# Masking in attention: a minimum on VectorE behind the exponential in place of a matmul on TensorE ahead of it

## The chip, the cores and the metric

The kernel runs on the 8 cores of one Trainium2 chip. Each core has its own engines: TensorE (PE in the rows, PEld for its weight loads), VectorE (DVE), ScalarE (ACT), GpSimd (POOL) and SyncE, which issues most transfers. The metric is the device time of the slowest core in microseconds. Cores do not talk to each other: two of them share one batch of four, each with every second query, and every core reads the weights of the feed-forward part in full.

## The reference

Cut to what matters (16 heads of 32, 512 queries, 1601 keys, batch 4; the queries are also the residual):

```
x = x + tanh(g_xattn) * attention(layernorm(x), ctx, ctx)
x = x + tanh(g_ffn)  * ffn(layernorm(x), w_gate, w_up, w_down)

scores = q @ k.T / sqrt(32)
causal = ki <= qi + (1601 - 512)
scores = where(causal, scores, -10000.0)
attention = softmax(scores) @ v

h = silu(x @ w_gate) * (x @ w_up)        # 2048 wide
h = h where it is one of the 2 largest of its 4 neighbours, else 0
ffn = h @ w_down
```

All in float32. The mask cuts a diagonal band through the last 512 keys; a masked key gets weight zero.

## The kernel before, in words

A core has 256 queries. It works on heads in pairs: heads 0 and 1 (pair 0) run one after the other while keys still arrive, then pairs 1 to 7 run in the loop that this document is about, and the feed-forward part follows. A pair's keys are cut into 13 tiles of 128 (0 to 12, the last one 65 rows). For each tile TensorE makes the scores transposed, keys on partitions and queries along the free axis, both heads side by side in one PSUM bank (`score`, L1128); ScalarE takes the exponential into `probs`, a ring of six buffers in SBUF (L736); TensorE multiplies `probs` with the values, which carry a column of ones for the denominator (`values`, L1149, two instructions for each head and tile).

The exponential needs the row maximum ahead of it. So TensorE also makes the scores of a later pair the other way round, in chunks of up to 512 keys in three PSUM banks `ps_max` (`score_max`, L1054), and VectorE reads each chunk's maximum (`read_max`, L820, or L817 where the mask has to be added), joins them (`join_max`, L828), and TensorE turns them into a row (`max_row`, L1063) that goes with the queries into the scores.

The five steps of a pair are written out in `PAIR_STEPS`: tiles 0 to 2, 3 to 5, 6 to 8, 9 and 10, 11 and 12. In each step TensorE's queue has the scores of the step's tiles, then the band matmuls of those tiles that need one, two chunks, the value products of the step before, and the other chunks. `CHUNKS_AT` puts 4, 3, 3, 0 and 4 chunks into the steps. VectorE's queue follows the same steps: in step 1 `add_attention` (L846, L848, L853) puts the result of the pair before into `x_sb`, in step 2 there are statistics (L860), in step 3 the joining. Each engine works its queue in this order; semaphores hold a step until its operand is there. A chunk's matmul waits until VectorE has read the chunk three before it (`max_read`), since it takes that bank.

The tiles 8 to 12 cross the mask's edge (`HIDING`). Each has a band of 31, 64, 64, 64 and 33 queries for each head in which part of the keys is hidden. Before, `hide` (L1138) adds -1e30 there by one more matmul into the same bank: the identity times `band_b`, in bf16. The scores' signal `s_ready` comes from it.

Beside this, ScalarE and GpSimd split float32 operands into a rounded part and a rest: ScalarE rounds (L619, L599, L691), GpSimd subtracts (k_stack L399, kT_lo L510, the weights' rests L503), 128x512 or more in one instruction. In pairs 2 to 7 four such weight parts are done a pair, behind the exponentials of tiles 3, 5, 7 and 9 (`EARLY`).

Of the kernel before, what the change touches and what calls it, by code (L numbers as in the profile page):

```python
# [46 lines left out]
def build(nc, SK, x, k3, kT, v, consts, g_xattn, g_ffn, w_gate, w_up, w_down, out):  # L47
# [19 lines left out]
    def key_rows(kt):  # L67
        return KLAST if kt == KT - 1 else P
# [76 lines left out]
    with ExitStack() as es, ExitStack() as attention, ExitStack() as ffn:  # L145
# [59 lines left out]
        band_b = att_sb("band_b", [P, 2, BAND], BF16)  # L205
        hidden_out = att_sb("hidden_out", [P, MASK_W])
# [88 lines left out]
        exp_done = sem("exp_done")  # L295
        pv_done = sem("pv_done")
# [199 lines left out]
        def _(pool):  # L496
# [29 lines left out]
            pool.tensor_tensor(merge[:, :], ident[:, 0:VW], ident[:, 64:64 + VW], ALU.add)  # L526
            pool.tensor_copy(band_b[:, :, :], band_sb.unsqueeze(1).to_broadcast([P, 2, BAND])).then_inc(masks_ready, 1)
# [261 lines left out]
        def _(dve):  # L789
# [212 lines left out]
        def _(pe):  # L1002
# [113 lines left out]
            def score(u, kt):  # L1116
# [8 lines left out]
                for hh in range(2):  # L1125
# [3 lines left out]
                                     q_stack[:, h, q0:], start=hh == 0, stop=hh == 1 and kt not in HIDING)  # L1129
                if kt not in HIDING:  # L1130
                    last.then_inc(s_ready, 1)

            def hide(u, kt):

                K = key_rows(kt)
                i0, c0, w = band(kt)
                bank = score_bank(u, kt)[0:K, :].rearrange("p (h q) -> p h q", h=2)
                pe.matmul(bank[:, :, i0:i0 + w], ident_b[:, 0:K], band_b[:, :, c0:c0 + w], start=False, stop=True  # L1138
                          ).then_inc(s_ready, 1)

# [77 lines left out]
            for u in range(1, PAIRS):  # L1218
                for step, tiles in enumerate(PAIR_STEPS):
# [166 lines left out]
```

## Time and profile before

| | |
|---|---|
| median of 3 runs | 206.93 us (206.74 to 210.47) |
| the profiled execution | 209.65 us, span of its slowest core 207.9 us |
| spans of the eight cores | 203.7 to 207.9 us |
| pairs 1 to 7 on the slowest core | about 42.8 to 130.1 us of the span |
| busy: TensorE, weight loads | 200.0 us (96%), 144.7 us (70%) |
| busy: VectorE, ScalarE, GpSimd | 127.8 us (61%), 129.8 us (62%), 79.7 us (38%) |

An engine's busy time is the sum of its instructions' spans with overlaps counted once; TensorE's are pipelined, so being busy doesn't mean that it works at its peak. A row of a timeline has the start in the span, how long the group lasts, the engine, line, operation, output<-input with their shapes, how many, and in brackets the idle time of the engine ahead of it with the one that ended it.

### The profile page before, as it was taken

To read this page: it belongs to the slowest core of one execution; us is meant where nothing else is said; L and a number is where in the kernel's file an instruction comes from. 1 tells how busy PE (TensorE), PEld (TensorE's weight loads), DVE (VectorE), ACT (ScalarE), POOL (GpSimd) and SP (SyncE) were. 2 spreads that over 40 slices of the span, in tenths; PEclk is the share of its full clock that TensorE was granted. 3 is DMA by queue.
4 is the path that set the end of the run, shared out by engine and by line. 5 is a ranking of instruction groups with operands and counts; after the bars stand their busy time and mean duration, and the time that the engine had idled before them with its cause. 6 is when DMAs were issued, how large, how long until landed. Compare 5 with 4: busy or idle time off the path is not lost.

```text
span 207.9 us, 3832 instructions; the slowest of 8 cores (203.7 to 207.9 us)
## 1 busy us (share of the span) xinstructions
PE 200.0 (96%) x1420; PEld 144.7 (70%) x1420; DVE 127.8 (61%) x333; ACT 129.8 (62%) x263; POOL 79.7 (38%) x66
## 2 busy tenths in 40 slices
PE   5999999979999999999999999899999999999994
PEld 1454555646675766757667576389999999988884
DVE  3745877746584875848958520755593396486732
ACT  2079968685786696866758787067576916963200
POOL 8199878386755078450724527000101100110000
PEclk9999999979999999999999999999999999999999
DMA  7899976889479799986600000720598997299002
GB/s 165 223 221 344 229 144 124 223 253 293 180 152 222 185 357 268 216 227 224 257 3 0 0 3 0 287 121 0 131 277 262 279 311 161 25 195 184 2 0 101
DMA packets 7898, 35.58 MB, mean 171 GB/s; under 512 B 1468, under 2 KB 2876, under 8 KB 5704
## 3 DMA queue, kind: packets, MB, share of 16 engines
q1 hardware_dynamic: 6584, 29.58, 49.6%
q0 software_dynamic: 720, 5.24, 12.8%
q10 hardware_dynamic: 576, 0.53, 0.9%
q8 instruction: 11, 0.18, 0.3%
q14 instruction: 7, 0.06, 0.1%
HBM read 28.69 MB, written 0.52 MB: 141 GB/s over the span
## 4 chain that ended last, share of the span: by engine, by line
PE 77%; DMA 8%; SPq 4%; DVE 4%; POOL 3%; issue 2%; ACT 1%; ACTq 0%; POOLq 0%
PE ps_o L1149 19%; PE ps_max L1276 11%; PE ps_s L1276 11%; PE ps_max L1054 11%; PE ps_o L1293 10%; PE ps_s L1128 9%; DMA k_raw<-k 8%; SPq L456 4%; POOL k_stack L399 3%; PE ps_o L1063 1%; PE ps_max L1128 1%; PE ps_s L1138 1%; DVE xn L571 1%; PE ps_s L1293 1%; PE ps_o L1166 1%
## 5 line engine op out<-in xcount | busy, mean ns | idle before, releaser
L820 DVE TENSOR_REDUCE max_part<-ps_max 128x1 f32<-128x512 f32 (+1 forms) x80 | 49.6, 644 | 17.5 <-PE ps_max L1054 16.9
L736 ACT ACTIVATE probs<-ps_s 128x512 f32<-128x512 f32 (+4 forms) x85 | 42.8, 533 | 19.6 <-PE ps_s L1128 13.4
L1054 PE MATMUL ps_max<-k_stack,q_stack 96*128 96x512 f32 (+2 forms) x112 | 41.3, 418 | 0.2
L1149 PE MATMUL ps_o<-probs,v_ones 128*33 128x256 f32 (+4 forms) x364 | 41.3, 359 | 0.0
L399 POOL TENSOR_TENSOR k_stack<-k_raw,k_stack 32x512 fp32r<-32x512 f32 (+4 forms) x25 | 31.4, 1275 | 13.9 <-ACT k_stack L619 13.7
L1149 PEld LDWEIGHTS ps_o<-probs,v_ones 128*33 128x33 f32 (+1 forms) x364 | 18.2, 112 | 16.2 <-ACT probs L736 3.6
L1054 PEld LDWEIGHTS ps_max<-k_stack,q_stack 96*128 96x128 f32 x112 | 19.3, 191 | 14.0 <-issue 5.9
L503 POOL TENSOR_TENSOR w_early_lo<-w_early_raw,w_early_hi 128x512 fp32r<-128x512 f32 x16 | 20.3, 1278 | 18.6 <-ACT w_early_hi L691 18.6
L1128 PE MATMUL ps_s<-q_stack,k_stack 97*128 97x256 f32 (+4 forms) x170 | 24.7, 275 | 1.4 <-ACT probs L736 1.4
L1128 PEld LDWEIGHTS ps_s<-q_stack,k_stack 97*128 97x128 f32 (+1 forms) x170 | 22.8, 185 | 3.7 <-ACT probs L736 1.6
L691 ACT ACTIVATE w_early_hi<-w_early_raw 128x512 fp32r<-128x512 f32 x32 | 20.0, 626 | 0.8 <-DMA w_early_raw<-w_down 0.8
L619 ACT ACTIVATE k_stack<-k_raw 96x512 fp32r<-96x512 f32 (+4 forms) x25 | 15.3, 624 | 8.0 <-DMA k_raw<-k 8.0
L1173 PE MATMUL ps_o<-warm 128*128 128x512 bf16 x53 | 15.8, 428 | 2.3 <-DVE ps_o L792 2.3
L817 DVE CUSTOM_DVE_ANT_0 hidden_out<-ps_max,consts_sb 128x322 f32<-128x322 f32 (+1 forms) x32 | 14.5, 454 | 4.5 <-PE ps_max L1054 4.1
L540 POOL DMA_DIRECT2D w_early_lo<-w_down x4 | 3.4, 862 | 34.1 <-ACT w_early_lo L694 34.1
L503 POOL TENSOR_TENSOR w_mid_lo<-w_mid_raw,w_mid_hi 128x512 fp32r<-128x512 f32 x8 | 10.2, 1278 | 12.8 <-ACT w_mid_hi L691 12.8
L1173 PEld LDWEIGHTS ps_o<-warm 128*128 128x128 bf16 x53 | 5.5, 107 | 10.0 <-issue 4.0
L846 DVE RECIPROCAL den_inv<-ps_o 128x4 f32<-128x4 f32 x8 | 1.5, 183 | 17.6 <-PE ps_o L1166 15.0
L1293 PE MATMUL ps_o<-w_early_lo,kept_hi 128*128 128x512 f32 (+1 forms) x32 | 12.0, 376 | 0.0
L1293 PE MATMUL ps_o<-w_early_hi,kept_hi 128*128 128x512 f32 (+1 forms) x32 | 12.0, 376 | 0.0
L1293 PE MATMUL ps_o<-w_early_hi,kept_lo 128*128 128x512 f32 (+1 forms) x32 | 12.0, 376 | 0.0
L971 DVE SCALAR_TENSOR_TENSOR silu<-silu,ps_max 128x512 f32<-128x512 f32 x8 | 5.5, 686 | 8.5 <-ACT silu L771 8.5
(168 smaller groups left out, 408.4 us busy)
## 6 DMA issues: line engine op xcount, KB each, us to landing
k_raw<-k SPq DMA_DIRECT2D x8, 600.8 KB, 10.5
w_early_raw<-w_down SPq DMA_DIRECT2D x4, 1024.0 KB, 11.9
w_early_lo<-w_down POOLq DMA_DIRECT2D x4, 1024.0 KB, 10.6
v_ones<-v SPq DMA_DIRECT2D x4, 858.0 KB, 13.1
k_stack<-kT_hi SPq DMA_DIRECT2D x16, 200.2 KB, 4.8
w_early_raw<-w_gate SPq DMA_DIRECT2D x2, 1024.0 KB, 12.1
w_early_raw<-w_up SPq DMA_DIRECT2D x2, 1024.0 KB, 15.5
kT_raw<-kT SPq DMA_DIRECT2D x2, 801.0 KB, 8.1
```

The source lines that it names most:

```text
L399: eng.tensor_tensor(lo, k3_raw[2 * HD:3 * HD, r % 2, hh, a:b], lo.bitcast(F32), ALU.subtract).then_inc(k3_lo_ready, 1)
L503: pool.tensor_tensor(lo[:, s], w_raw(q)[:, s], hi[:, s].bitcast(F32), ALU.subtract).then_inc(w_lo_pool, 1)
L619: act.activation(k_stack[0:3 * HD, 2 * r + hh, a:b], k3_raw[:, r % 2, hh, a:b], ACT.Copy).then_inc(k3_hi_ready, 1)
L691: act.activation(hi[:, s], w_raw(q)[:, s], ACT.Copy).then_inc(w_hi_ready, 1)
L736: act.activation(probs[0:K, e % P_RING, :, q0:SQ], score_bank(u, kt)[0:K, :].rearrange("p (h q) -> p h q", h=2)[:, :, q0:SQ], ACT.Exp, sca ...
L820: dve.tensor_reduce(part, bank[:, 0:w], AX.X, ALU.max).then_inc(max_read, 1)
L1054: pe.matmul(bank[:, 0:w], q_stack[0:3 * HD, 2 * u + hh, P * t:P * t + P], k_stack[0:3 * HD, slot(2 * u + hh), a:a + w], start=True, stop=T ...
L1128: last = pe.matmul(bank[0:K, SQ * hh + q0:SQ * hh + SQ], k_stack[:, slot(h), P * kt:P * kt + K], q_stack[:, h, q0:], start=hh == 0, stop=h ...
L1149: last = pe.matmul(unit_bank(u)[64 * hh:64 * hh + VW, q0:SQ], v_ones[0:K, g % 2, kt, 2 * (u % 2) + hh, 0:VW], probs[0:K, e % P_RING, hh, q ...
L1173: pe.matmul(bank[:, :], warm[:, 0:P], warm[:, :], start=True, stop=True)
L1276: last = pe.matmul(bank[n % 2][:, SQ * mm:SQ * mm + SQ], w[:, c, 2 * d + mm, :], xx[:, c, :], start=mm == 0 and c == 0 and k == 0, stop=mm ...
L1293: last = pe.matmul(bank[:, 0:b - a], x[:, j, m, P * t:P * t + P], w[:, m, a:b], start=j == first and m == 0 and k == 0, stop=j == JB - 1 a ...
```

## The change

`hide` and its call go; the last score matmul of every tile signals `s_ready`. GpSimd makes one more constant at the start, `most`, a [128, 64] tile with 0 where the band hides and 3e38 elsewhere. A new function on VectorE, `cut`, takes, for each tile of `HIDING`, the minimum of `probs` and `most` over the band of both heads, in place, once the exponential is done, and signals `cut_done`; `values` waits for that instead of `exp_done` at these tiles. VectorE's queue has the cuts of a step's tiles at the start of the next step. Pair 0, which has its own code, keeps its band matmuls.

```diff
+            pool.tensor_scalar(most[:, :], band_sb, -1.0, 3e38, ALU.is_ge, ALU.mult)
             pool.tensor_copy(band_b[:, :, :], band_sb.unsqueeze(1).to_broadcast([P, 2, BAND])).then_inc(masks_ready, 1)
...
+            def cut(u, tiles):
+
+                for kt in tiles:
+                    if kt in HIDING:
+                        e, K = exp_of(u, kt), key_rows(kt)
+                        i0, c0, w = band(kt)
+                        dve.wait_ge(exp_done, e + 1)
+                        p = probs[0:K, e % P_RING, :, i0:i0 + w]
+                        dve.tensor_tensor(p, p, most[0:K, c0:c0 + w].unsqueeze(1).to_broadcast([K, 2, w]), ALU.min
+                                          ).then_inc(cut_done, 1)
...
             for u in range(1, PAIRS):
                 for step in range(len(PAIR_STEPS)):
+                    if step > 0:
+                        cut(u, PAIR_STEPS[step - 1])
+                    elif u > 1:
+                        cut(u - 1, PAIR_STEPS[-1])
                     if step == JOIN_STEP and u + 1 < PAIRS:
                         join_max(u + 1)
...
+            cut(PAIRS - 1, PAIR_STEPS[-1])
             add_attention(PAIRS - 1)
...
-                                     q_stack[:, h, q0:], start=hh == 0, stop=hh == 1 and kt not in HIDING)
-                if kt not in HIDING:
-                    last.then_inc(s_ready, 1)
-
-            def hide(u, kt):
-
-                K = key_rows(kt)
-                i0, c0, w = band(kt)
-                bank = score_bank(u, kt)[0:K, :].rearrange("p (h q) -> p h q", h=2)
-                pe.matmul(bank[:, :, i0:i0 + w], ident_b[:, 0:K], band_b[:, :, c0:c0 + w], start=False, stop=True
-                          ).then_inc(s_ready, 1)
+                                     q_stack[:, h, q0:], start=hh == 0, stop=hh == 1)
+                last.then_inc(s_ready, 1)
...
-                pe.wait_ge(exp_done, e + 1)
+                if kt in HIDING:
+                    pe.wait_ge(cut_done, cut_of(u, kt) + 1)
+                else:
+                    pe.wait_ge(exp_done, e + 1)
...
-                    for kt in tiles:
-                        if kt in HIDING:
-                            hide(u, kt)
```

VectorE's queue from the joining in step 3 through step 4 into the next pair's step 0, before (L820 and L817 are the reads of chunks; a row that ends in xN stands for N alike):

```order
L828 TENSOR_REDUCE neg_max<-max_part 128x2 [waits row_ready,max_read]
L828 TENSOR_REDUCE neg_max<-max_part 128x2
L820 TENSOR_REDUCE max_part<-ps_max 128x1 [waits max_scored] x2
L817 ISA hidden_out,max_part<-ps_max,consts_sb 128x322 [waits max_scored]
L817 ISA max_part 128x1
L820 TENSOR_REDUCE max_part<-ps_max 128x1 [waits max_scored] x3
L817 ISA hidden_out,max_part<-ps_max,consts_sb 128x256 [waits max_scored]
```

The same place in the changed kernel, whose lines have moved (L871 is the cut, L827 and L824 the reads, L835 the joining):

```order
L871 TENSOR_TENSOR probs<-probs,most 128x2x31 [waits exp_done]
L835 TENSOR_REDUCE neg_max<-max_part 128x2 [waits row_ready,max_read]
L835 TENSOR_REDUCE neg_max<-max_part 128x2
L871 TENSOR_TENSOR probs<-probs,most 128x2x64 [waits exp_done] x2
L827 TENSOR_REDUCE max_part<-ps_max 128x1 [waits max_scored] x2
L824 ISA hidden_out,max_part<-ps_max,consts_sb 128x322 [waits max_scored]
L824 ISA max_part 128x1
L827 TENSOR_REDUCE max_part<-ps_max 128x1 [waits max_scored]
L871 TENSOR_TENSOR probs<-probs,most 128x2x64 [waits exp_done]
L871 TENSOR_TENSOR probs<-probs,most 65x2x33 [waits exp_done]
L827 TENSOR_REDUCE max_part<-ps_max 128x1 [waits max_scored] x2
L824 ISA hidden_out,max_part<-ps_max,consts_sb 128x256 [waits max_scored]
```

The cut of tile 8 stands ahead of the joining, those of 9 and 10 ahead of step 4's four reads, and those of 11 and 12 between these and the four reads of the next step 0.

TensorE's queue in step 4, before (L1128 scores, L1138 band, L1054 chunks, L1149 values of tiles 9 and 10):

```order
L1128 MATMUL ps_s<-q_stack,k_stack 65x34 [waits exp_done]
L1128 MATMUL ps_s<-q_stack,k_stack 65x34
L1138 MATMUL ps_s<-band_b,ident_b 128x2x64
L1138 MATMUL ps_s<-band_b,ident_b 65x2x33
L1054 MATMUL ps_max<-k_stack,q_stack 128x512 [waits max_read,stack_loaded11]
L1054 MATMUL ps_max<-k_stack,q_stack 128x512 [waits max_read]
L1149 MATMUL ps_o<-probs,v_ones 33x225 [waits exp_done]
```

and in the changed kernel (L1152, L1078, L1167):

```order
L1152 MATMUL ps_s<-q_stack,k_stack 65x34 [waits exp_done]
L1152 MATMUL ps_s<-q_stack,k_stack 65x34
L1078 MATMUL ps_max<-k_stack,q_stack 128x512 [waits max_read,stack_loaded11]
L1078 MATMUL ps_max<-k_stack,q_stack 128x512 [waits max_read]
L1167 MATMUL ps_o<-probs,v_ones 33x225 [waits cut_done]
```

The two band matmuls are gone, and the values wait for VectorE where they waited for ScalarE.

## Rows read from the trace of the kernel before

**Rows 1.** The page: the chain that ended last, share of the span by engine and by line.
```profile
PE 77%; DMA 8%; SPq 4%; DVE 4%; POOL 3%; issue 2%; ACT 1%; ACTq 0%; POOLq 0%
PE ps_o L1149 19%; PE ps_max L1276 11%; PE ps_s L1276 11%; PE ps_max L1054 11%; PE ps_o L1293 10%; PE ps_s L1128 9%; DMA k_raw<-k 8%; SPq L456 4%; POOL k_stack L399 3%; PE ps_o L1063 1%; PE ps_max L1128 1%; PE ps_s L1138 1%; DVE xn L571 1%; PE ps_s L1293 1%; PE ps_o L1166 1%
```

**Rows 2.** Busy time by stretch: PE, PEld, DVE, ACT, POOL, then clock, DMA share, GB/s.
```profile
100.00:110.00 10.00, 10.00 (x83) 6.50 (x81) 6.99 (x20) 6.14 (x14) 4.00 (x4) 1.00 0.20 82
```

**Rows 3.** Timeline of TensorE, pair 5: each band group and its follower.
```profile
101.09 0.20 PE L1138 MATMUL ps_s<-band_b,ident_b 128*128 128x62 bf16 x1
101.13 0.67 PE L1054 MATMUL ps_max<-k_stack,q_stack 96*128 96x512 f32 x2
...
103.79 0.29 PE L1138 MATMUL ps_s<-band_b,ident_b 128*128 128x128 bf16 x2
104.01 0.41 PE L1149 MATMUL ps_o<-probs,v_ones 128*33 128x256 f32 x2
...
106.11 0.26 PE L1138 MATMUL ps_s<-band_b,ident_b 128*128 128x128 bf16 x2
106.21 0.48 PE L1054 MATMUL ps_max<-k_stack,q_stack 96*128 96x512 f32 x1
```

**Rows 4.** Timeline of VectorE, step 4 of pair 5 into pair 6: reads of chunks.
```profile
106.73 1.29 DVE L820 TENSOR_REDUCE max_part<-ps_max 128x1 f32<-128x512 f32 x2 [2.46 <-PE ps_max L1054]
...
108.50 1.84 DVE L820 TENSOR_REDUCE max_part<-ps_max 128x1 f32<-128x512 f32 x3
```

**Rows 5.** Timeline of TensorE, step 0 of pair 6: values of tiles 11 and 12, weights of chunk h.
```profile
109.29 0.43 PE L1149 MATMUL ps_o<-probs,v_ones 128*33 128x97 f32 x8
...
110.00 0.19 PEld L1054 LDWEIGHTS ps_max<-k_stack,q_stack 96*128 96x128 f32 x1 [0.16 <-DVE max_part L820]
```

**Rows 6.** Groups by form, busy us, mean ns; and one line's ns min/median/max.
```profile
L848 DVE TENSOR_TENSOR att<-ps_o,den_inv 128x128 f32<-128x128 f32 x8 | 2.3, 292 | 0.3
```
```profile
L853 DVE SCALAR_TENSOR_TENSOR x_sb<-att,tanhs,x_sb x8: 352/821/1051, 45.2 to 131.5; 128x128 f32<-128x128 f32 x8
```

**Rows 7.** Timeline, step 1 of pair 5: a subtraction on GpSimd and VectorE's L853.
```profile
98.89 1.28 POOL L503 TENSOR_TENSOR w_early_lo<-w_early_raw,w_early_hi 128x512 fp32r<-128x512 f32 x1 [5.50 <-ACT w_early_hi L691]
...
99.27 1.05 DVE L853 SCALAR_TENSOR_TENSOR x_sb<-att,tanhs,x_sb 128x128 f32<-128x128 f32 x1
```

**Rows 8.** Timeline, pair 1 into pair 2: GpSimd's subtractions, reads of d, e, f.
```profile
53.63 3.77 POOL L510 TENSOR_TENSOR kT_lo<-kT_raw,kT_hi 128x1024 fp32r<-128x1024 f32 x2 [1.34 <-ACT kT_hi L599]
...
56.17 1.84 DVE L820 TENSOR_REDUCE max_part<-ps_max 128x1 f32<-128x512 f32 x3
```

**Rows 9.** Timeline, pair 3, steps 3 and 4: GpSimd, read of a, values of 9, 10.
```profile
77.44 4.98 POOL L503 TENSOR_TENSOR w_early_lo<-w_early_raw,w_early_hi 128x512 fp32r<-128x512 f32 x4
...
80.58 1.29 DVE L820 TENSOR_REDUCE max_part<-ps_max 128x1 f32<-128x512 f32 x2 [2.45 <-PE ps_max L1054]
80.71 0.85 PE L1149 MATMUL ps_o<-probs,v_ones 128*33 128x225 f32 x8
```

**Rows 10.** Timeline, pair 7: GpSimd, exponential of tile 8, last value products.
```profile
126.36 0.67 ACT L736 ACTIVATE probs<-ps_s 128x512 f32<-128x512 f32 x1
126.61 1.28 POOL L503 TENSOR_TENSOR w_mid_lo<-w_mid_raw,w_mid_hi 128x512 fp32r<-128x512 f32 x1 [0.21 <-ACT w_mid_hi L691]
...
128.21 1.27 POOL L503 TENSOR_TENSOR w_mid_lo<-w_mid_raw,w_mid_hi 128x512 fp32r<-128x512 f32 x1 [0.32 <-ACT w_mid_hi L691]
...
129.00 1.08 PE L1149 MATMUL ps_o<-probs,v_ones 128*33 128x225 f32 x16
```

**Rows 11.** Busy time by stretch of core 1, ahead of the pairs' steady part.
```profile
42.00:44.00 2.00, 1.23 (x10) 1.19 (x10) 0.06 (x1) 2.00 (x6) 1.68 (x2) 1.00 0.82 266
44.00:46.00 2.00, 2.00 (x12) 1.21 (x13) 1.28 (x4) 1.88 (x5) 2.00 (x3) 0.53 0.98 282
46.00:48.00 2.00, 2.00 (x12) 0.90 (x9) 0.82 (x4) 0.00 (x0) 1.60 (x2) 0.62 1.00 262
```

**Rows 12.** Timeline of GpSimd at the start: the smallest constant.
```profile
18.87 0.25 POOL L526 TENSOR_TENSOR merge<-consts_sb 128x33 f32<-128x33 f32 x1
```

More of the change, by code:

```diff
@@ L205, in build @@
         band_b = att_sb("band_b", [P, 2, BAND], BF16)
+        most = att_sb("most", [P, BAND])
         hidden_out = att_sb("hidden_out", [P, MASK_W])
@@ L295, in build @@
         exp_done = sem("exp_done")
+        cut_done = sem("cut_done")
         pv_done = sem("pv_done")
@@ L345, in exp_of, with cut_of @@
             return ALONE * len(STEPS) + KT * (u - 1) + kt
+        def cut_of(u, kt):
+            return len(HIDING) * (u - 1) + HIDING.index(kt)
         def exp_alone(hh, step):
@@ L898, in _ @@
             dve.wait_ge(tanh_ready, 1)
+            dve.wait_ge(masks_ready, 1)
             for u in range(1, PAIRS):
                 for step in range(len(PAIR_STEPS)):
+                    if step > 0:
+                        cut(u, PAIR_STEPS[step - 1])
+                    elif u > 1:
+                        cut(u - 1, PAIR_STEPS[-1])
                     if step == JOIN_STEP and u + 1 < PAIRS:
```

## The prediction

> **What bounds the kernel now.** First the chain of waits [rows 1]: 77% of the span is TensorE, and its largest lines are the value products (L1149), the chunk products for the row maxima (L1054) and the scores (L1128). Then the stretch of pair 5 and its neighbours by engine [rows 2]: TensorE is busy without a gap at full clock, VectorE 7.0 and ScalarE 6.1 of 10 us. So a matmul removed from a pair is time gained, as long as the operands of the next one are there. What has to be asked is whether VectorE, with 3 us free in 10, has them free at the right moment.
>
> Starts of successive TensorE groups show what a band matmul takes [rows 3]: in pair 5 the one of tile 8 starts at 101.09 and its follower at 101.13, 0.04 us; those of tiles 9 and 10 at 103.79 and 104.01, 0.22; those of 11 and 12 at 106.11 and 106.21, 0.10. That is 0.36 us in a pair. (The durations in these rows, 0.2 us and more, are latency and overlap the next matmul.)
>
> VectorE at the seam of two pairs [rows 4, 5]: it is idle for 2.46 us, because step 3 has no chunk, and from 106.73 it reads eight chunks back to back, four of step 4 (I call them a to d) and four of the next step 0 (e to h). Row 108.50 holds the reads of d, e and f: 1.84 us for three, each 0.685 long, so they start 0.58 apart; e is read from 109.08 to 109.77. TensorE's matmul of h needs the bank of e, and its weight load comes at 110.00, 0.23 behind that end, after a short idle time whose releaser is VectorE. **So VectorE's chain from a to e already sets when h can go**, and the value products of tiles 11 and 12, at 109.29, come right behind the end of d's read (108.50 + 0.685 = 109.19).
>
> **The change, term by term.**
>
> *Removed: 35 band matmuls.* Pairs 1 to 6: 6 x 0.36 = 2.2 us of TensorE, all on the path. In pair 7 they are in the net term below. Scores also become ready up to 0.3 us earlier for tiles 9 and 10, since they no longer stand behind the band; ScalarE's exponentials start earlier by that, which buys nothing by itself as TensorE is the bound, but gives the cuts slack.
>
> The page "VectorE: DVE Perf Modes" of the Trainium skill, in its section on the TRN2 errata, gives a matmul as the larger of 60 and 6 plus its columns, in cycles: 68, three times 134 and 72 for the five of a pair, my estimate 0.23 us at 2.4 GHz. By it the first six pairs give back 1.4 instead of 2.2 us and the result would be 0.8 us longer (rival 3 below is this case). The sum goes by the rows, since starts contain whatever else the band costs the queue.
>
> *Added: 35 cuts on VectorE.* No row shows a minimum of two SBUF tensors. The nearest is the product of L848, 128 elements a partition as in a cut, 0.292 us [rows 6]; its follower on VectorE can start some 0.08 to 0.1 us before its end, as the reads do (0.685 long, 0.58 to 0.6 apart). I take 0.21 us of VectorE a cut, 0.29 until the result is there, and 0.2 until another engine has seen it. Bounds: 0.14 (if a narrow one counts by its width) and 0.352, the undisturbed L853. Five of them add 1.1 us to a pair of 13 us: VectorE is not full.
>
> *Where they lie.* The cut of tile 8 comes behind step 2's reads, in front of the maxima's joining: that has over a microsecond until TensorE asks for the row. Tiles 9 and 10 fall into the 2.46 us in which VectorE is idle. Tiles 11 and 12 stand between d's and e's read, in the middle of the chain. Values of 12 then wait for the end of d (109.19), two cuts (0.42) and the 0.2 us of the signal; e, and with it h, are 0.42 us later. Nothing behind h gives it back in that pair, since TensorE had no gap. This meets five seams, 1-2 to 5-6 (pair 7 has no maxima to read): 5 x 0.42 = 2.1 us. Bounds 1.4 and 3.5 from the bounds of a cut. So an ordinary pair gets 0.36 back and pays 0.42.
>
> *What the cuts meet on GpSimd.* L853 takes 0.352 us in some pairs and 1.051 in others [rows 6], and the long ones are those that GpSimd's subtraction overlaps: L853 starts at 99.27, GpSimd's began at 98.89 and ends at 100.17, and L853 ends 0.15 behind it [rows 7]. L853 reads two SBUF tensors, as a cut does; L848, just ahead of it and in the same subtraction, has one input in PSUM, and its eight have a mean of 0.292. The Trainium skill, "SBUF — State Buffer", section "Who interferes with whom", says that a VectorE instruction with two SBUF inputs and a GpSimd one that reads SBUF lock each other out, the later one waiting for the whole of the first; the trace agrees, 1.051 against 0.352 us. From the rows, then, a cut that comes during such a subtraction ends 0.15 us behind it.
> - Pair 1: kT_lo's two subtractions occupy GpSimd from 53.63 to 57.40, while d's read ends at about 56.85 [rows 8]. The cuts of 11 and 12 are held, about 0.6 us more.
> - Pair 3: GpSimd runs four subtractions without a gap, 77.44 to 82.42 [rows 9]. The three cuts of tiles 8, 9 and 10 get in at their seams, 78.7, 79.9 and 81.2. The read of a (80.58) goes to 81.3, and the values of tile 10, due about 0.4 us after 80.71, wait until 81.5. About 0.7 us more.
> - Pairs 2, 4, 5, 6: the cut of tile 10 is held by the fourth subtraction (in pair 5 from 105.2 to 106.5, some 0.3 earlier after the change), but a is read from 106.4 on: hidden, just, and taken as nothing. If GpSimd began 0.3 us later than I think, each of the four would cost 0.3.
> - Pair 7: nothing covers here. Tile 8's exponential ends at 127.03, the cut is held to 127.9, its values at about 127.96 wait 0.3. Tile 10's is held by the subtraction of 128.21 to 129.48, and behind it come the cuts of 11 and 12, seen by TensorE at 130.1 to 130.3, where the last value product now ends at 130.08 [rows 10]. With the band's matmuls gone, net +0.3 us.
>
> *One GpSimd instruction more at the start,* 128x64, ahead of the masks' signal. The nearest row, 0.25 us [rows 12]; ScalarE copies the row only when an earlier rounding is done, so I take 0.05 of 0 to 0.25.
>
> **Sum**: -2.2 + 2.1 + 0.6 + 0.7 + 0.3 + 0.05 = +1.6 us. The profiled execution took 209.65 us (span 207.9), so 211.2. It is above the median, 206.93, because its slowest core had a stretch at the lower clock [rows 11]; that lies ahead of the pairs' steady part and the change doesn't touch it. The same difference on the median: **208.5 us**. With the lower bounds (1.4 at the seams, nothing held in pairs 1 and 3, no start) it is -2.2 + 1.4 + 0.3 = -0.5, or 206.4; with the upper ones (3.5 and 0.25) +3.2, or 210.1, and 1.2 more, 211.3, if the four hidden cuts of tile 10 cost 0.3 each.
>
> **Rivals.**
> 1. *The gain comes through* (slack I don't see swallows the cuts). For it: VectorE is only 70% busy, and h's idle time is short, so the reads may catch up. Against: rows 5 name VectorE as the releaser at this very matmul in each pair. If the seams cost nothing and only pairs 1, 3 and 7 pay, -2.2 + 1.6 = -0.6, 206.3; if these are covered too, 204.7, still within 2%. Chance 0.25.
> 2. *TensorE's clock falls.* Rows 11: core 1 was busy for 1.23 of 2 us before its clock stood at 0.53 for the next 2 us and near 0.6 for 2 more; a fall costs about 4 x 0.45 = 1.8 us. New gaps of 0.5 to 1 us at the seams of pairs 1 and 3 are of similar kind, if smaller. On top of the sum one fall gives 210.3, two 212.1, slower by over 2%. It decides once the held cuts of pairs 1 and 3 leave TensorE idle for about as much as in these rows. Against: those gaps are single, and the clock is full through all pairs now, with gaps of 0.2 us. Chance 0.13.
> 3. *The removal returns little*, because the time between starts that I gave to the band is the next group's own wait for its weights. For it: 0.22 in one step against 0.10 in another for two like matmuls. With a third of the gain left, -0.7 + 3.75, it is 210.0. Chance 0.12.
>
> My forecast, a small loss that hardly shows, has 0.5. A measurement of this kernel tells about 2%, 4.1 us, from no change: below 202.8 is faster, above 211.1 slower. Faster needs all of the gain and more, 0.03; slower needs a clock fall or the upper bounds together, 0.15; the rest, 0.82, is within. Range 205.2 to 211.5: it takes in rival 1 with part of its best case, rival 3, and one clock fall.
>
> **What would show it.** VectorE, L871 (the cut): 35 of them, 0.29 us where GpSimd rests, up to 1 us in pairs 3 and 7. TensorE, values of tile 11 and 12: idle time in front of them released by VectorE, about 0.4 us at seams 1-2 to 5-6. A period of 13.1 us from pair 4 to 5 as now; below 12.9 would speak for rival 1, above 13.4 for dearer cuts than I took. Pair 1 to 2 and pair 3 to 4 longer by 0.6 to 0.9. No row of granted clock below 1 behind 50 us; one would be rival 2. The forecast is wrong if a cut takes VectorE twice what L848 does, if e's read starts no later than now, or if the held cuts of pairs 1 and 3 miss GpSimd.

## The result and the profile after

The changed kernel takes 209.09 us (median of 7 runs, 208.44 to 209.52), the kernel before 207.90 (7 runs, 206.74 to 210.47). The ratio is 1.0056, with a 95% interval of 1.003 to 1.0081: 1.2 us slower (0.6 to 1.7), less than 2%. The prediction was 1.6 us slower; its 208.5 us started from a median of 206.93 for the kernel before, which the larger number of runs puts at 207.90.

From the page of the changed kernel: its span, busy times, the chain that ended last by engine, and two groups (busy us, mean ns | idle time ahead and what ended it):

```profile
span 206.8 us, 3798 instructions; the slowest of 8 cores (204.8 to 206.8 us)
PE 198.1 (96%) x1385; PEld 141.8 (69%) x1385; DVE 142.7 (69%) x368; ACT 129.3 (63%) x263; POOL 80.3 (39%) x67
PE 83%; DVE 10%; ACT 4%; issue 1%; POOL 0%; DVEq 0%; POOLq 0%
L1167 PE MATMUL ps_o<-probs,v_ones 128*33 128x256 f32 (+4 forms) x364 | 40.8, 352 | 1.5 <-DVE probs L871 1.1
L871 DVE TENSOR_TENSOR probs<-probs,most 128x128 f32<-128x128 f32 (+2 forms) x35 | 16.9, 508 | 6.3 <-ACT probs L743 5.9
```

VectorE is in the chain with 10% of the span, where it had 4% [rows 1], and the value products now wait for the cut. The 35 cuts keep VectorE busy for 16.9 us, 0.508 each on average, well over the 0.29 of L848 [rows 6]: some are held. The profiled executions are of cores with and without a fall of the clock, so I compare one thing that is free of it: the time from one pair's turn (transpose) of the attention output to the next pair's on TensorE (step 1 of each pair), as the median of the eight cores. It repeats on undisturbed cores within 0.05 us, with one exception (core 3 of run 8, 13.15 against 12.84 from pair 4 to 5).

| interval between pairs | 1-2 | 2-3 | 3-4 | 4-5 | 5-6 | 6-7 | 7 to its end | sum |
|---|---|---|---|---|---|---|---|---|
| before | 14.36 | 13.07 | 13.06 | 13.08 | 13.07 | 10.79 | 8.33 | 85.75 |
| the changed kernel | 14.89 | 13.01 | 13.78 | 13.01 | 13.01 | 10.54 | 8.48 | 86.73 |
| difference | +0.53 | -0.06 | +0.72 | -0.07 | -0.06 | -0.25 | +0.15 | +0.98 |

So 0.98 of the 1.2 us lies between these marks, and the rest is within the interval. Pairs 1 and 3 lose 1.25 us and pair 7 0.15; an ordinary pair gains 0.06, and pair 6, which has no seam to pay, 0.25.

**An ordinary seam.** Timeline of the changed kernel, pair 5 into pair 6, to be read against rows 4 and 5. The rows are, in order, the chunks a and b, the reads of a and b, the read of d, the chunks e and f, the cuts of tiles 11 and 12, the weights of their values, the reads of e and f, these values, the chunks g and h, h's weights, and the next scores:

```profile
105.09 0.71 PE L1078 MATMUL ps_max<-k_stack,q_stack 96*128 96x512 f32 x2
105.61 1.29 DVE L827 TENSOR_REDUCE max_part<-ps_max 128x1 f32<-128x512 f32 x2
...
107.38 0.69 DVE L827 TENSOR_REDUCE max_part<-ps_max 128x1 f32<-128x512 f32 x1
...
107.70 0.55 PE L1078 MATMUL ps_max<-k_stack,q_stack 96*128 96x512 f32 x2
107.98 0.42 DVE L871 TENSOR_TENSOR probs<-probs,most 128x128 f32<-128x128 f32 x2
108.31 0.31 PEld L1167 LDWEIGHTS ps_o<-probs,v_ones 128*33 128x33 f32 x8 [0.42 <-DVE probs L871]
108.32 1.08 DVE L827 TENSOR_REDUCE max_part<-ps_max 128x1 f32<-128x512 f32 x2
108.32 0.43 PE L1167 MATMUL ps_o<-probs,v_ones 128*33 128x97 f32 x8
108.67 0.89 PE L1078 MATMUL ps_max<-k_stack,q_stack 96*128 96x256 f32 x2
109.05 0.19 PEld L1078 LDWEIGHTS ps_max<-k_stack,q_stack 96*128 96x128 f32 x1 [0.19 <-DVE max_part L827]
...
109.39 0.87 PE L1152 MATMUL ps_s<-q_stack,k_stack 97*128 97x256 f32 x6
```

The same place in the kernel before, its chunks e and f, g and h, and the next scores:

```profile
108.82 0.55 PE L1054 MATMUL ps_max<-k_stack,q_stack 96*128 96x512 f32 x2
...
109.65 0.85 PE L1054 MATMUL ps_max<-k_stack,q_stack 96*128 96x256 f32 x2
...
110.33 0.87 PE L1128 MATMUL ps_s<-q_stack,k_stack 97*128 97x256 f32 x6
```

The cuts occupy VectorE from 107.98 to 108.32, 0.34 us. From e to the values it is 0.62 us on TensorE (107.70 to 108.32), before 0.47 (108.82 to 109.29), and from g to the next scores 0.72 (108.67 to 109.39) against 0.68 (109.65 to 110.33). The seam costs 0.19, not 0.42: 0.15 of it is the values' own wait, which is for the cut of tile 11 alone, as that of tile 12 ends while tile 11's values run, and 0.04 is the later read of e. The weights of h load 0.05 behind the end of e's read (108.32 + 0.685 = 109.00); in the kernel before it was 0.23 (109.77 to 110.00). There was slack of some 0.18 us in the place that I had called bound.

**The held cuts.** Timeline rows of GpSimd, VectorE and TensorE in pair 5, at the seam of pairs 1 and 2, and in pair 3:

```profile
104.05 1.27 POOL L509 TENSOR_TENSOR w_early_lo<-w_early_raw,w_early_hi 128x512 fp32r<-128x512 f32 x1 [1.15 <-ACT w_early_hi L698]
104.33 1.13 DVE L871 TENSOR_TENSOR probs<-probs,most 128x128 f32<-128x128 f32 x1 [0.56 <-ACT probs L743]
```
```profile
51.47 3.76 POOL L516 TENSOR_TENSOR kT_lo<-kT_raw,kT_hi 128x1024 fp32r<-128x1024 f32 x2 [1.23 <-ACT kT_hi L606]
...
54.51 1.00 DVE L871 TENSOR_TENSOR probs<-probs,most 128x128 f32<-128x128 f32 x2
55.43 0.43 PE L1167 MATMUL ps_o<-probs,v_ones 128*33 128x97 f32 x8 [0.66 <-DVE probs L871]
```
```profile
75.88 5.07 POOL L509 TENSOR_TENSOR w_early_lo<-w_early_raw,w_early_hi 128x512 fp32r<-128x512 f32 x4
...
76.16 1.08 DVE L871 TENSOR_TENSOR probs<-probs,most 128x62 f32<-128x62 f32 x1
...
77.29 0.63 PE L1167 MATMUL ps_o<-probs,v_ones 128*33 128x256 f32 x4 [0.17 <-DVE probs L871]
77.30 2.52 DVE L871 TENSOR_TENSOR probs<-probs,most 128x128 f32<-128x128 f32 x2
...
79.16 1.19 PE L1167 MATMUL ps_o<-probs,v_ones 128*33 128x225 f32 x8
79.74 1.27 DVE L827 TENSOR_REDUCE max_part<-ps_max 128x1 f32<-128x512 f32 x2
```

In pair 5 the cut of tile 10 takes 1.13 us and ends at 105.46, 0.14 behind GpSimd's end, and a's read starts at 105.61 as if nothing had been: hidden. In pair 1 two cuts take 1.00 and TensorE is idle 0.66 us for them. In pair 3 three cuts take 3.6 us, one GpSimd instruction each, and the read of a starts only at 79.74, behind them. The values of tile 8 wait as well (77.29). Against run 1 below, which has neither band nor cut, the steps on TensorE in pair 3 are longer by 0.36 us where tile 8's values are (76.06 to 77.85, there 74.45 to 75.88), by 0.33 where those of tiles 9 and 10 are (79.16 to 80.27, there 77.19 to 77.97) and by 0.30 ahead of those of tiles 11 and 12 (81.52 to 82.28, there 79.15 to 79.61).

### The profile page after: what moved, and what is told of

The parts are those of the page before. It is cut to its first block, busy times and chain, and to the rows that moved or that the text cites. A ratio compares the mean times of both kernels' runs of the same rounds, so it can differ in the third digit from the quotient of the medians.

```text
span 206.8 us, 3798 instructions; the slowest of 8 cores (204.8 to 206.8 us)
## 1 busy us (share of the span) xinstructions
PE 198.1 (96%) x1385; PEld 141.8 (69%) x1385; DVE 142.7 (69%) x368; ACT 129.3 (63%) x263; POOL 80.3 (39%) x67
## 4 chain that ended last, share of the span: by engine, by line
PE 83%; DVE 10%; ACT 4%; issue 1%; POOL 0%; DVEq 0%; POOLq 0%
PE ps_o L1167 16%; PE ps_max L1078 12%; PE ps_max L1291 11%; PE ps_s L1291 11%; PE ps_o L1308 10%; PE ps_s L1152 7%; PE ps_o L1191 6%; PE ps_o L1135 3%; DVE max_part L827 3%; DVE probs L871 2%; DVE hidden_out L824 2%; PE ps_s L1112 1%; ACT k_stack L626 1%; DVE xn L578 1%; PE ps_o L1087 1%
## 5 line engine op out<-in xcount | busy, mean ns | idle before, releaser
L827 DVE TENSOR_REDUCE max_part<-ps_max 128x1 f32<-128x512 f32 (+1 forms) x80 | 49.3, 642 | 5.8 <-PE ps_max L1078 4.9
L1167 PE MATMUL ps_o<-probs,v_ones 128*33 128x256 f32 (+4 forms) x364 | 40.8, 352 | 1.5 <-DVE probs L871 1.1
L1078 PE MATMUL ps_max<-k_stack,q_stack 96*128 96x512 f32 (+2 forms) x112 | 41.7, 417 | 0.1
L1167 PEld LDWEIGHTS ps_o<-probs,v_ones 128*33 128x33 f32 (+1 forms) x364 | 17.4, 110 | 18.6 <-DVE probs L871 6.7
L1078 PEld LDWEIGHTS ps_max<-k_stack,q_stack 96*128 96x128 f32 x112 | 19.4, 188 | 14.1 <-issue 6.4
L1152 PE MATMUL ps_s<-q_stack,k_stack 97*128 97x256 f32 (+4 forms) x170 | 24.7, 275 | 0.3 <-DVE max_part L827 0.3
L1152 PEld LDWEIGHTS ps_s<-q_stack,k_stack 97*128 97x128 f32 (+1 forms) x170 | 22.8, 185 | 2.5 <-issue 0.7
L871 DVE TENSOR_TENSOR probs<-probs,most 128x128 f32<-128x128 f32 (+2 forms) x35 | 16.9, 508 | 6.3 <-ACT probs L743 5.9
L1191 PE MATMUL ps_o<-warm 128*128 128x512 bf16 x53 | 16.6, 447 | 2.3 <-DVE ps_o L799 2.3
L824 DVE CUSTOM_DVE_ANT_0 hidden_out<-ps_max,consts_sb 128x322 f32<-128x322 f32 (+1 forms) x32 | 14.4, 451 | 4.5 <-PE ps_max L1078 4.1
```

The source lines that it names most:

```text
L827: dve.tensor_reduce(part, bank[:, 0:w], AX.X, ALU.max).then_inc(max_read, 1)
L871: dve.tensor_tensor(p, p, most[0:K, c0:c0 + w].unsqueeze(1).to_broadcast([K, 2, w]), ALU.min).then_inc(cut_done, 1)
L1078: pe.matmul(bank[:, 0:w], q_stack[0:3 * HD, 2 * u + hh, P * t:P * t + P], k_stack[0:3 * HD, slot(2 * u + hh), a:a + w], start=True, stop=T ...
L1152: last = pe.matmul(bank[0:K, SQ * hh + q0:SQ * hh + SQ], k_stack[:, slot(h), P * kt:P * kt + K], q_stack[:, h, q0:], start=hh == 0, stop=h ...
L1167: last = pe.matmul(unit_bank(u)[64 * hh:64 * hh + VW, q0:SQ], v_ones[0:K, g % 2, kt, 2 * (u % 2) + hh, 0:VW], probs[0:K, e % P_RING, hh, q ...
L1191: pe.matmul(bank[:, :], warm[:, 0:P], warm[:, :], start=True, stop=True)
```

## The experiments

Two accounts of the seam and of the removal stood against each other: the prediction's (B: 0.36 us back in a pair, 0.42 paid at a seam) and the one that the steps above suggest (A: 0.19 paid, and 0.25 back, which is 0.19 and the 0.06 that an ordinary pair gains). Their sums for the changed kernel differ by little, so each term had to be taken alone. The table gives each run's ratio to the kernel before (5 to 12 executions of each) and the intervals, as above.

| run | ratio, 95% interval | 1-2 | 2-3 | 3-4 | 4-5 | 5-6 | 6-7 | 7 to end | sum, against 85.75 |
|---|---|---|---|---|---|---|---|---|---|
| 1 no mask in the pairs | 0.9915 (0.9887 to 0.9943) | 14.04 | 12.83 | 12.70 | 12.84 | 12.84 | 10.55 | 8.04 | -1.91 |
| 2 band and cut | 1.0115 (1.0082 to 1.0147) | 15.01 | 13.25 | 13.78 | 13.23 | 13.25 | 10.79 | 8.63 | +2.20 |
| 3 GpSimd reads nothing | 0.9936 (0.9909 to 0.9963) | 14.30 | 12.84 | 12.90 | 12.86 | 12.83 | 10.38 | 8.11 | -1.53 |
| 4 seam's load doubled | 1.0165 (1.0142 to 1.0188) | 15.23 | 13.35 | 14.12 | 13.36 | 13.34 | 10.55 | 8.73 | +2.93 |
| 5 cut 8 to 10 | 0.9990 (0.9967 to 1.0013) | 14.23 | 12.93 | 13.45 | 12.95 | 12.94 | 10.66 | 8.48 | -0.11 |
| 6 cut 11, 12 | 1.0044 (1.0015 to 1.0073) | 15.01 | 13.14 | 13.15 | 13.14 | 13.14 | 10.67 | 8.37 | +0.87 |
| 7 cuts on GpSimd | 0.9958 (0.9916 to 1.0000) | 14.49 | 12.83 | 12.70 | 12.83 | 12.90 | 10.61 | 8.74 | -0.65 |
| 8 the same, pair 7's end with bands | 0.9995 (0.9954 to 1.0037) | 14.49 | 12.83 | 12.70 | 12.84 | 12.91 | 10.61 | 8.37 | -0.99 |
| 9 before, L853 not locked | 0.9986 (0.9957 to 1.0015) | 14.35 | 13.01 | 13.06 | 13.04 | 13.04 | 10.74 | 8.33 | -0.18 |
| 10 as 5, GpSimd ordered | 0.9901 (0.9863 to 0.9939) | 14.23 | 12.76 | 12.80 | 12.80 | 12.76 | 10.50 | 8.17 | -1.73 |
| 11 as 8, GpSimd ordered | 0.9915 (0.9883 to 0.9947) | 14.59 | 12.65 | 12.69 | 12.69 | 12.67 | 10.38 | 8.38 | -1.70 |

**1. Neither band nor cut.** `CUTS` and `BANDS` take the place of `HIDING` in `cut`, `values` and, where bands stay, in `score` and `hide`.

```diff
+    CUTS, BANDS = [], []
-                    if kt in HIDING:
+                    if kt in CUTS:
```

> Neither band matmul nor cut in pairs 1 to 7, so masked keys keep their weight there: what the removal alone returns. Theory A (revised by the steps of an ordinary pair, before and after): the band costs TensorE 0.25 us in a pair and some 0.2 in pair 7, so 1.7 us less than the kernel before, ratio 0.992, period from pair 4 to 5 of 12.8 us. Theory B (my prediction's term): 0.36 us in a pair, 2.7 us in all, ratio 0.987, period 12.7. Rival C (the removal returns little): under 1 us, ratio 0.996 or more.

Measured 0.9915 and -1.91 us, an ordinary interval of 12.84: A. B's 0.987 and the rival's 0.996 lie outside the interval. The removal gives back 0.24 in pairs 2, 4, 5 and 6, 0.36 in pair 3, 0.32 in pair 1 and 0.29 in pair 7. That pair 3 gives back what the rows said and the others less asks for a reason; run 3 has it.

**2. Band and cut both.**

```diff
+    CUTS, BANDS = [8, 9, 10, 11, 12], [8, 9, 10, 11, 12]
```

> Band matmuls and cuts both: the loss terms alone. Theory A: 0.2 us at each ordinary seam, 0.9 in pair 1, 1.0 in pair 3, 0.3 in pair 7, in all 2.8 us, ratio 1.0135, period from pair 4 to 5 of 13.25 us. Theory B: 0.42 at each of five seams and the held cuts, 3.8 us, ratio 1.018, period 13.5. If the removal had returned nothing, this would equal the changed kernel, 1.006.

Measured 1.0115 and +2.20 us: 0.18 at each ordinary seam (13.25 against 13.07), 0.65 in pair 1, 0.72 in pair 3, nothing in pair 6, 0.30 in pair 7. B's 1.018 lies outside the interval. A's 1.0135 lies inside, but the marks give 2.20 us where A had 2.8, and what is missing is in pairs 1 and 3. That the band's matmuls give the held cuts some cover there I infer; without a band the cuts cost more: the changed kernel less run 1 is 0.85 in pair 1, 0.18, 1.08 in pair 3, 0.17, 0.17, 0, 0.44, in all 2.9.

**3. GpSimd's subtractions replaced by a fill.**

```diff
-                    pool.tensor_tensor(lo[:, s], w_raw(q)[:, s], hi[:, s].bitcast(F32), ALU.subtract
-                                       ).then_inc(w_lo_pool, 1)
+                    pool.memset(lo[:, s].bitcast(F32), 0.0).then_inc(w_lo_pool, 1)
...
-                pool.tensor_tensor(kT_lo[:, a:b], kT_raw[:, later(g), a:b], kT_hi[:, a:b].bitcast(F32), ALU.subtract
-                                  ).then_inc(k_lo_ready, 1)
+                pool.memset(kT_lo[:, a:b].bitcast(F32), 0.0).then_inc(k_lo_ready, 1)
```

> The changed kernel, but GpSimd fills the rests of the keys of groups 2 and 3 and of the first six weight pieces with zeros in place of subtracting, so it no longer reads SBUF there (those rests are left out of the result). Theory A and B: no cut is held; pair 1 to 2 shorter by 0.6 us, 3 to 4 by 0.7, pair 7 by 0.3: 1.6 us less than the changed kernel, ratio to before 0.998, and no cut longer than 0.35 us except beside the first keys' subtractions in pair 1. Rival: the long steps of pairs 1 and 3 come from VectorE's load or the exponential, then 1.005 and the same two long steps.

Measured 0.9936: the interval leaves out 0.998 and the rival's 1.005. Pair 1 to 2 is 0.59 shorter than in the changed kernel, pair 3 to 4 0.88, pair 7 0.37: that the holding is GpSimd's is shown. The fills are shorter (0.53 us where the subtractions took 1.28), but it isn't that: tile 10's cut in pair 5 lies inside one (101.14 to 101.67) and takes 0.29 us. But every ordinary interval is shorter too, by about 0.17, though no held cut costs anything there. Where it goes is in step 2; first run 1 (no mask), then run 3, timelines of pair 5 (L861 and L858 are before's L853, then the two chunks behind the scores, then the values):

```profile
95.58 1.05 DVE L861 SCALAR_TENSOR_TENSOR x_sb<-att,tanhs,x_sb 128x128 f32<-128x128 f32 x1
...
97.40 0.71 PE L1079 MATMUL ps_max<-k_stack,q_stack 96*128 96x512 f32 x2
...
98.04 1.49 PE L1168 MATMUL ps_o<-probs,v_ones 128*33 128x256 f32 x12
```
```profile
95.67 0.35 DVE L858 SCALAR_TENSOR_TENSOR x_sb<-att,tanhs,x_sb 128x128 f32<-128x128 f32 x1
...
97.49 0.54 PE L1076 MATMUL ps_max<-k_stack,q_stack 96*128 96x512 f32 x2
...
97.96 1.49 PE L1165 MATMUL ps_o<-probs,v_ones 128*33 128x256 f32 x12
```

The two chunks take TensorE 0.64 us where L853 is locked for 1.05 us, and 0.47 where it isn't: the reads behind L853 are late, and the second chunk's bank with them. The same place with the band, in the kernel before (the values; rows 3 have the band's start) and in run 9, the kernel before without the lock (the band, the values):

```profile
101.72 1.49 PE L1149 MATMUL ps_o<-probs,v_ones 128*33 128x256 f32 x12
```
```profile
98.32 0.20 PE L1139 MATMUL ps_s<-band_b,ident_b 128*128 128x62 bf16 x1
...
98.93 1.49 PE L1150 MATMUL ps_o<-probs,v_ones 128*33 128x256 f32 x12
```

With the lock, band and chunks together are 0.63 (101.09 to 101.72), as long as the chunks alone. So tile 8's band lay in the shadow of VectorE's delay, and its removal gave nothing back. Without the lock they are 0.61 (98.32 to 98.93) against 0.47: there the band costs 0.14, and not the 0.04 between its start and its follower's. In pair 3, where L853 and GpSimd don't meet (0.352 us), its removal gave back 0.12 (0.36 less the 0.24 of the other pairs).

**4. The load at the seam doubled.**

```diff
+        twice = att_sb("twice", [P, 3 * BAND + 2])
...
+                        m = most[0:K, c0:c0 + w].unsqueeze(1).to_broadcast([K, 2, w])
+                        if kt >= KT - 2:
+                            at = 2 * BAND * (kt - KT + 2)
+                            dve.tensor_tensor(twice[0:K, at:at + 2 * w].rearrange("p (h q) -> p h q", h=2), m, m, ALU.min)
+                        dve.tensor_tensor(p, p, m, ALU.min).then_inc(cut_done, 1)
```

Ahead of each cut of tiles 11 and 12 stands one more minimum of the same size, of `most` with itself, whose result nothing reads.

> The changed kernel with one more VectorE instruction of a cut's size, into a scratch tile, in front of each cut of tiles 11 and 12. Theory A: the slack of 0.2 us at a seam is used up by the cuts, so the added 0.42 us shows in full at five seams, +2.1 us and a little in pairs 6 and 7, ratio to before 1.016. Theory B says the same for this run. Rival D (VectorE has slack at the seam that isn't used up): under 1 us more, ratio under 1.010.

Timeline of pair 5 into pair 6: chunks e and f, the four instructions of VectorE, the values, the read of e, the chunks g and h:

```profile
108.35 0.55 PE L1082 MATMUL ps_max<-k_stack,q_stack 96*128 96x512 f32 x2
108.64 0.28 DVE L875 TENSOR_TENSOR twice<-most 128x128 f32<-128x128 f32 x1
...
109.17 0.53 PE L1171 MATMUL ps_o<-probs,v_ones 128*33 128x97 f32 x8 [0.28 <-DVE probs L876]
...
109.31 1.08 DVE L828 TENSOR_REDUCE max_part<-ps_max 128x1 f32<-128x512 f32 x2
...
109.63 0.92 PE L1082 MATMUL ps_max<-k_stack,q_stack 96*128 96x256 f32 x2
```

Four instructions take VectorE 0.67 us (108.64 to 109.31), two took 0.34. The second 0.33 costs 0.34 us in each of five seams, all of it; the first 0.34 cost 0.18. Rival D, that slack is left, falls. Ratio 1.0165, as expected.

**5 and 6. The two halves.**

```diff
+    CUTS, BANDS = [8, 9, 10], [11, 12]      # run 5
+    CUTS, BANDS = [11, 12], [8, 9, 10]      # run 6
```

> Tiles 8 to 10 are cut on VectorE, tiles 11 and 12 keep their band matmuls, so nothing stands between the reads of d and e. Theory A: an ordinary pair gets 0.14 us back and pays nothing, pair 1 is not held, pair 3 still pays 0.7 and pair 7 some 0.1: -0.8 + 0.8, ratio 1.000, period from pair 4 to 5 of 12.93 us. Theory B: 0.26 back in a pair, -1.6 + 0.8, ratio 0.996. Rival (every cut costs, wherever it lies): three fifths of the loss stay, 1.004.

> The other half: tiles 11 and 12 cut on VectorE, tiles 8 to 10 with band matmuls. Theory A: 0.11 us back in a pair, 0.19 paid at five seams, 0.6 more in pair 1, 0.2 in pair 7: +1.0 us, ratio 1.005, period from pair 4 to 5 of 13.15 us, pair 3 no longer than the others. Theory B: 0.10 back, 0.42 paid: +2.3 us, ratio 1.011.

Run 5 0.9990, run 6 1.0044; of B's figures run 5's 0.996 lies just below the interval, run 6's 1.011 well above. Ordinary intervals 12.94 and 13.14 (A had 12.93 and 13.15). The cuts of tiles 8 to 10 cost an ordinary pair nothing, in VectorE's idle time; pair 3 is 0.5 us longer than these with them (13.45 against 12.94), and is not with run 6's cuts (13.15 against 13.14). In run 6 a seam's 0.19 and the 0.11 of its two bands leave the 0.07 by which its ordinary pairs are longer than before.

**7 and 8. The cuts on GpSimd,** as a product with 0 or 1, 0.41 us for 128 elements a partition. `most` is 1 where nothing is hidden, and GpSimd's queue is written out: in an ordinary pair three weight parts, cuts 8, 9, 10, the fourth part, cuts 11, 12. Run 8 keeps the bands of 11 and 12 in pair 7.

```diff
+                pool.tensor_tensor(p, p, most[0:K, c0:c0 + w].unsqueeze(1).to_broadcast([K, 2, w]), ALU.mult
+                                   ).then_inc(cut_done, 1)
...
+            PLAN = {1: (8, 9, 10, 4, 11, 12, 5), 3: (4, 5, 8, 0, 9, 10, 1, 11, 12, 2, 3),
+                    PAIRS - 1: (0, 1, 8, 2, 9, 10, 11, 12, 3)}
+            PLAN_REST = (0, 1, 2, 8, 9, 10, 3, 11, 12)
```

> [...] If the seam and the locks are the losses, an ordinary pair gets 0.25 us back and nothing is paid but up to 0.5 us in pair 7 and 0.3 in pair 1: about -1.2 us, ratio 0.994. Rival: GpSimd's instruction (0.25 us for 33 elements, 1.28 for 512, so perhaps 0.45 for 128) and its order make the value products wait, ratio 1.00 or more.

> As the run before, but tiles 11 and 12 of pair 7 keep their band matmuls, since there a GpSimd cut of each would stand in the chain to the feed-forward part. 0.3 us less than the run before, ratio 0.993; if the two are equal, the end of pair 7 is not what the cuts delay.

Run 7's ordinary intervals are those without a mask (12.83), so the cuts are free there, but for 0.06 in each of pairs 5 and 6; pairs 1 and 7 pay 0.45 and 0.70. Its ratio, 0.9958 (0.9916 to 1.0000), takes in the expected 0.994. Run 8's intervals show pair 7 0.37 us shorter than run 7's, as expected. Its ratio is a miss: 0.9995 (0.9954 to 1.0037) leaves out the expected 0.993, and isn't below run 7's. The marks give -0.99 us; why the whole doesn't show it is open. A product also differs from a minimum where an exponential is infinite, since infinity times 0 isn't 0; no run here tests that.

**9. The kernel before with L853 out of GpSimd's way.**

```diff
                 if u - EARLY_PERIOD in range(EARLY_SLOTS):
+                    pool.wait_ge(x_added, u)
                     split_lo(u - EARLY_PERIOD)
```

> The kernel before, masks on TensorE, but GpSimd begins the weight parts of pairs 2 to 7 only when VectorE's L853 of that pair is done. If L853's lock against GpSimd delays a chunk's read and with it TensorE by 0.17 us in the pairs where they meet (2, 4, 5 and 6; in pair 3 and 7 they don't), these four intervals go from 13.07 to 12.9 us, -0.7 us in all, ratio 0.997. Rival: the 1.05 us of L853 are covered and nothing changes, 1.000; or GpSimd's parts come late for what needs them, above 1.000.

A miss in size: 0.03 to 0.06 us in each of the four intervals, not 0.17, and 0.9986 can't be told from 1. With the lock gone the band of tile 8 stands in the open and takes nearly all of it, 0.61 us for band and chunks where they had 0.63 (run 3). Band and lock cover each other; removing either alone gives next to nothing (0.0 and 0.04), both together 0.17, by runs 3 and 10.

**10 and 11. The ordered versions.** Run 10 is run 5 with these waits in GpSimd's `split_lo`; run 11 is run 8 with the first of them, and pair 1 with the bands of 11 and 12 as well.

```diff
+                    u = q + EARLY_PERIOD
+                    if n == 0:
+                        pool.wait_ge(x_added, u)
+                    if (u, n) == (PAIRS - 1, 2):
+                        pool.wait_ge(cut_done, cut_of(u, CUTS[0]) + 1)
+                    if (u, n) == (3, 0) or n == 3:
+                        pool.wait_ge(cut_done, cut_of(u, CUTS[-1]) + 1)
```

> As the run that cuts tiles 8 to 10 on VectorE and keeps the band matmuls of 11 and 12, but GpSimd's weight parts wait where they would lock VectorE: the first part for L853, the fourth for tile 10's cut, all of pair 3 for that pair's cuts, the third of pair 7 for tile 8's cut. That run was 0.1 us under the kernel before; the ordering should give 0.5 us in pair 3, 0.17 in four pairs and 0.1 in pair 7: -1.4 us, ratio 0.993. Rival: the waits only move GpSimd's parts onto other instructions of VectorE, ratio 0.998 or more.

> Cuts on GpSimd as a multiplication, pairs 1 and 7 with the band matmuls of tiles 11 and 12, and GpSimd's first part of each pair behind L853. The sum of the steps of the run before with GpSimd cuts (-1.0 us), 0.3 in pair 1 and 0.17 in four pairs: -2.0 us, ratio 0.990, intervals of 12.65 us in pairs 2 to 6. Rival: GpSimd's own queue becomes late (it has about 8 us of work in a pair of 13), ratio 0.996 or more.

Timeline of run 10, pair 5: L853's like, GpSimd's first two parts, the cut of tile 10, GpSimd's fourth part:

```profile
97.72 0.35 DVE L868 SCALAR_TENSOR_TENSOR x_sb<-att,tanhs,x_sb 128x128 f32<-128x128 f32 x1
98.15 2.52 POOL L517 TENSOR_TENSOR w_early_lo<-w_early_raw,w_early_hi 128x512 fp32r<-128x512 f32 x2 [5.79 <-DVE x_sb L868]
...
103.49 0.29 DVE L879 TENSOR_TENSOR probs<-probs,most 128x128 f32<-128x128 f32 x1 [0.55 <-ACT probs L751]
103.86 1.27 POOL L517 TENSOR_TENSOR w_early_lo<-w_early_raw,w_early_hi 128x512 fp32r<-128x512 f32 x1 [1.64 <-DVE probs L879]
```

VectorE's instructions have their undisturbed 0.35 and 0.29, and GpSimd starts behind them. Against run 5 this gives 0.17 in the ordinary pairs, 0.65 in pair 3 and 0.31 in pair 7. Run 10 is at 0.9901 (0.9863 to 0.9939), 205.87 us: the shortest of all by its median, below both the kernel before and the changed one, and it keeps the minimum. Run 11, 0.9915, expected at 0.990, is equal to it within the intervals; its ordinary pairs are shorter (12.67). Its pair 1 is a miss: 0.3 us shorter than run 8's was expected, and it is 0.10 longer (14.59 against 14.49). The bands of tiles 11 and 12 gave nothing there, so the 0.45 us that pair 1 pays in run 8 comes from elsewhere; I infer from the cuts of 8 to 10, which stand behind the keys' subtractions in GpSimd's queue.

## Why the prediction held, point by point

- **The sum's size and sign** held: +1.6 us forecast, +1.2 measured. But two of its terms were too large, a gain by 0.6 and a loss by 1.2 us, and that half of the second error is made up by the first is luck of this case.
- **"Removed: 35 band matmuls ... 6 x 0.36"** failed as a term: run 1 has 1.6 us for these six, 0.24 in an ordinary pair. The total of 0.36 is what nothing covers (pair 3 of run 1 has 0.36, and run 9's ordinary pairs are 0.35 to 0.37 longer than run 11's, both without the lock). Its shares were wrong: the starts gave 0.04, 0.22 and 0.10 for tile 8, for 9 and 10, and for 11 and 12, and the removals give 0.12 to 0.14 in the open, 0.14 and about 0.11. And "all on the path" was wrong: tile 8's share lay beside VectorE's delay from the locked L853. With the prediction's own share that would have been a loss of 0.04; with the measured one it is the whole 0.12. The page "VectorE: DVE Perf Modes" of the Trainium skill, section on the TRN2 errata, gave 0.23 by an estimate of mine. Run 1's 0.24 agrees with it only by the covering; where nothing covers, the 0.36 of pair 3 is above it.
- **"VectorE's chain from a to e already sets when h can go"** is the step that failed most. It rested on the idle time in rows 5, which is the weight load's, not TensorE's: the matmuls at that place were back to back, and the load would have come at 109.84 (109.65 and g's own load of 0.19) at the earliest. Run 4 shows where the bound begins: the first 0.34 us cost 0.18, the next 0.33 cost 0.34. The seams cost 5 x 0.18 = 0.9, not 2.1 us. Of the difference 0.4 is that two cuts take VectorE 0.34 and not 0.42, and the rest is that slack. The values don't wait for two cuts and 0.2 us of signal either: they start 0.05 behind the end of tile 11's cut (107.98 + 0.29 = 108.27, and 108.32), 0.15 later than before.
- **Pair 1, held cuts, 0.6:** 0.67 (0.85 less a seam). About 0.09 of it goes to the cuts of tiles 8 to 10 (run 5's pair 1 is 0.19 longer than run 1's, 0.10 of that for its two bands), which the prediction left out. **Pair 3, 0.7:** 0.90, and only in part where the prediction had it. The late read of a and the values of tile 10 are 0.39 us (0.33, and 0.06 ahead of the next scores); another 0.36 is the wait of tile 8's values, and some 0.15 more than at an ordinary seam comes ahead of tile 11's. The prediction had neither, so its 0.7 came near by a part that it missed. **Pairs 2, 4, 5, 6, hidden:** they are, the cut of tile 10 takes 1.13 us and nothing waits. What was read at L853 held for the cut, with the same end, 0.14 us behind GpSimd's, and run 3 shows that it is GpSimd's subtraction and not its being busy with a fill.
- **Pair 7, net +0.3:** +0.15 (0.44 for the cuts, 0.29 back).
- **The start, 0.05:** not visible; the median core has its first turn at 41.66 us, before at 41.91.
- **Rival 1** (the gain comes through) has a part of the truth, in the seams only; its 206.3 us is not reached. **Rival 3** has the other part: the removal returned three quarters. **Rival 2**, the clock: in the changed kernel no core's clock is low behind 47 us, but in run 4 that of one core of eight is, below.

The terms as they are: -1.63 for the bands, +0.9 at the seams, +0.67, +0.90 and +0.15 are +1.0 us, the 0.98 of the table. They have to add up, since each is a difference to run 1. What tests them are the runs that take other combinations: runs 5 and 6 came out as A had them, run 2 only in the ordinary pairs.

## What to carry to other kernels

An idle time belongs to the queue that shows it. A weight load that waits 0.16 us is no sign that its matmul does; whether TensorE is late is read from the starts of successive matmuls against their like elsewhere. A removed instruction gives back only what no other delay in the same place covers, so take the two away together before judging either. And before an instruction with two inputs in SBUF goes to VectorE, look up what GpSimd is doing at each of its places: here three of the five cuts, with GpSimd's work ordered around VectorE, gain 1.0% (run 10) where without the order they gain 0.1% (run 5), and the whole change without it loses 0.6%. The whole change with the order was not run.

## What the runs showed of the hardware

What a matmul costs isn't the time from its start to its follower's. The scores ahead of tiles 9 and 10's bands take 0.42 us to the first band (103.37 to 103.79), and to the next values 0.64 with the bands (104.01) and 0.50 without them (102.49 to 102.99 in the changed kernel). So the two cost 0.14 us, 0.07 each, where between starts there are 0.22.

GpSimd in its subtractions held VectorE's instructions with two SBUF inputs, instruction by instruction: in pair 3 of the changed kernel the three cuts each got in between two of four subtractions that had no gap between them, and each took 1.1 to 1.3 us for 0.2 to 0.3 of work. GpSimd lost little by it: its four took 5.07 us, before 4.98 [rows 9]. Beside a fill in place of a subtraction (run 3) a cut takes 0.29 us; the only long one there, 0.57, is pair 1's first, beside the subtraction of keys that run 3 leaves as it was. The Trainium skill, "SBUF — State Buffer", section "Who interferes with whom", says that a VectorE instruction with two SBUF inputs contends with a GpSimd one that reads SBUF, not with one that only writes it. The traces agree: 1.13 us beside a subtraction, 0.29 beside a fill.

A fall of TensorE's clock cost less here than my 1.8 us. Core 4 of the changed kernel has 16.26 us from pair 1 to 2 where its neighbours have 14.89, 1.4 more, with its clock at 0.82 for 1 us and at 0.50, the lower of its two levels, for 3, from 42 to 46 us, ahead of its first cut. Core 5 of run 8 stayed low to about 50 us and lost 2.4 (16.91 against 14.49). In the traces kept here one fall comes behind 50 us: core 0 of run 4 has 15.38 and 14.65 where the others have 15.23 and 13.35, 1.45 more together. It followed the gap that run 4 makes at the seam of pairs 1 and 2, a single wait of 0.87 us, from 53.37 to 54.24. That row, and the busy time by stretch behind it, with the granted clock behind POOL's:

```profile
54.24 0.53 PE L1171 MATMUL ps_o<-probs,v_ones 128*33 128x97 f32 x8 [0.87 <-DVE probs L876]
```
```profile
54.00:56.00 2.00, 1.65 (x15) 1.26 (x16) 2.00 (x8) 0.93 (x3) 0.00 (x0) 1.00 0.51 103
56.00:58.00 2.00, 2.00 (x12) 1.24 (x12) 1.01 (x4) 2.00 (x5) 0.86 (x1) 0.60 1.00 205
58.00:60.00 2.00, 2.00 (x11) 0.67 (x7) 1.57 (x4) 0.55 (x2) 1.68 (x2) 0.55 1.01 207
```

The seven other cores had a wait of 0.85 to 0.88 us at the same place and kept the full clock. What decides between them is open.
